# Fetching x by 16 row-indexed transfers from GpSimd in place of 4 plain transfers from SyncE

### Which function is being tuned?

```python
# x, ctx_1024: (8, 256, 256) float32
x = x + tanh(g_xattn[0]) * L0_xattn(layernorm(x), ctx, ctx)   # q * decayed running sum of k*v
x = x + tanh(g_ffn[0])   * L0_ffn(layernorm(x))               # 32 experts top 8, and 2 shared
x = x + tanh(g_xattn[1]) * L1_xattn(layernorm(x), ctx, ctx)   # windowed attention, 16 heads
x = x + tanh(g_ffn[1])   * L1_ffn(layernorm(x))               # 2 routed sources and a shared one

def layernorm(x, eps=1e-5):
    m = mean(x, axis=-1); v = var(x, axis=-1)
    return (x - m) / sqrt(v + eps)

def L0_xattn(q, k, v):            # r = 0.9 * r + k_t * v_t along the sequence, output q * r
    ...
```

### What does the change do?

SyncE no longer issues the four transfers of x. GpSimd, after the copy of the identity and ahead of the constants of the attention, writes the row numbers t*128 + p into a small integer tile and issues 16 indirect transfers, one for each tile of 128 rows of 1 KB. Each quarter's semaphore now counts four transfers, and in DRAM x lies in its plain order of rows.

```diff
--- before.py
+++ after.py
@@ -15,6 +15,7 @@
 
 F32 = mybir.dt.float32
 F16 = mybir.dt.float16
+I32 = mybir.dt.int32
 BF16 = mybir.dt.bfloat16
 ALU = mybir.AluOpType
 ACT = mybir.ActivationFunctionType
@@ -119,6 +120,7 @@
         dec, decay = decs[:, 0, :], decs[:, 1, :]
         halfs = sb("halfs", [P, NT])
         stats = sb("stats", [P, NT, 6])
+        row_of = sb("row_of", [P, NT], I32)
         mean = sb("mean", [P, NT])
         veps = sb("veps", [P, NT])
         rstd = sb("rstd", [P, NT])
@@ -200,6 +202,7 @@
 
 
         x_in = [sem(f"x_in{q}") for q in range(4)]
+        rows_named = sem("rows_named")
         ctx_loaded = [sem(f"ctx_loaded{q}") for q in range(4)]
         rows_loaded, cols_loaded, ctxT_loaded = sem("rows_loaded"), sem("cols_loaded"), sem("ctxT_loaded")
         ident_ready, consts_ready, att_consts = sem("ident_ready"), sem("consts_ready"), sem("att_consts")
@@ -295,7 +298,6 @@
             sp.dma_start(rows[:, :], rows_in.broadcast_to([P, ROWS])).then_inc(rows_loaded, 16)
             for q in range(4):
                 sp.dma_start(TM[:, 4 * q:4 * q + 4, :], ctx_in[:, 4 * q:4 * q + 4, :]).then_inc(ctx_loaded[q], 16)
-                sp.dma_start(X[:, 4 * q:4 * q + 4, :], x[:, 4 * q:4 * q + 4, :]).then_inc(x_in[q], 16)
             sp.dma_start(cols[:, :], cols_in).then_inc(cols_loaded, 16)
             for k in range(2):
                 sp.dma_start(ew_raw[:, k, :], wexp[k, :, :]).then_inc(ew_loaded[k], 16)
@@ -346,6 +348,12 @@
             nc.gpsimd.memset(halfs[:, :], -0.5)
             pool.wait_ge(ident_ready, 1)
             nc.gpsimd.tensor_copy(identb[:, :], ident[:, 0:P]).then_inc(consts_ready, 1)
+            nc.gpsimd.iota(row_of[:, :], [[P, NT]], base=0, channel_multiplier=1).then_inc(rows_named, 1)
+            pool.wait_ge(rows_named, 1)
+            for t in range(NT):
+                nc.gpsimd.indirect_dma_start(out=X[:, t, :], out_offset=None, in_=x,
+                                             in_offset=bass.IndirectOffsetOnAxis(ap=row_of[:, t:t + 1], axis=0))\
+                    .then_inc(x_in[t // 4], 16)
 
             def inverse_root(n, a=0, z=NT):
 
@@ -731,7 +739,7 @@
                                         ALU.subtract, ALU.mult).then_inc(turns[0].rows_ready, 1)
 
             def first_stats(q):
-                dve.wait_ge(x_in[q], 16)
+                dve.wait_ge(x_in[q], 4 * 16)
                 for t in range(4 * q, 4 * q + 4):
                     last = tile_stats(t)
                 return last
@@ -1609,7 +1617,7 @@
     def halves(w):
         return w.reshape(KC, P, -1).transpose(1, 0, 2).reshape(P, -1)
 
-    x = c(a["x"].reshape(NT, P, D).transpose(1, 0, 2))
+    x = c(a["x"].reshape(TOK, D))
     ctx = c(a["ctx_1024"].reshape(NT, P, D).transpose(1, 0, 2))
     ctxT = c(halves(a["ctx_1024"].reshape(TOK, D).T))
     experts = []
```

### What did one profiled run look like?

The page is one execution under the profiler, slowest core; times in us unless marked ns, Lnnn a source line. Parts: engine busy times, 40 slices in busy tenths (PEclk is TensorE's granted clock), DMA queues, the critical chain, the costliest instruction groups (busy, mean ns, idle before and its releaser), DMA issues.

```text
span 1189.5 us, 22100 instructions
## 1 busy us (share of the span) xinstructions
PE 1125.5 (95%) x8056; PEld 738.4 (62%) x8056; DVE 815.7 (69%) x1693; ACT 376.7 (32%) x566; POOL 368.9 (31%) x532
## 2 busy tenths in 40 slices
PE   4689999999999999999888999999998999999998
PEld 3355656656656566566555777777766666666665
DVE  7698777777777777777974566666665655555543
ACT  4522222222222222223134454555444222222222
POOL 7323232232332322323513356554456100000000
PEclk9699999999999999999876899999988999999999
DMA  5201111111111110110000000000000000000000
GB/s 209 98 31 44 31 42 43 43 43 29 40 43 43 43 41 32 43 43 14 1 9 1 10 11 10 1 9 9 10 10 1 1 1 19 1 18 0 18 1 18
DMA packets 10946, 33.13 MB, mean 28 GB/s; under 512 B 1680, under 2 KB 1680, under 8 KB 10768
## 3 DMA queue, kind: packets, MB, share of 16 engines
q1 hardware_dynamic: 10896, 32.45, 8.3%
HBM read 28.25 MB, written 2.10 MB: 26 GB/s over the span
## 4 chain that ended last, share of the span: by engine, by line
PE 80%; DVE 10%; POOL 3%; ACT 3%; issue 3%; DMA 1%; SPq 0%; DVEq 0%; POOLq 0%; ACTq 0%
PE ps L1219 22%; PE ps L1220 22%; PE ps L1221 22%; PE ps L1414 3%; PE ps L1411 2%; PE ps L1365 2%; DVE X L935 2%; PE ps L1362 2%; POOL TM L434 2%; PE ps L1389 1%; PE ps L1392 1%; PE ps L1391 1%; ACT sT_hi L607 1%; POOL stage L446 1%; DVE stats L688 1%
## 5 line engine op out<-in xcount | busy, mean ns | idle before, releaser
L404 POOL TENSOR_TENSOR H_lo<-prod,H_hi 128x512 f16<-128x512 f32 x136 | 157.6, 1159 | 379.7 <-DVE H_hi L817 343.6
L935 DVE SCALAR_TENSOR_TENSOR X<-ps,weight,X 128x256 f32<-128x256 f32 x544 | 224.7, 475 | 0.0
L1219 PE MATMUL ps<-hT_hi,ew_hi 128*128 128x512 f16 x544 | 207.8, 382 | 4.7 <-DVE ew_lo L802 4.0
L1220 PE MATMUL ps<-hT_lo,ew_hi 128*128 128x512 f16 x544 | 207.7, 382 | 0.0
L1221 PE MATMUL ps<-hT_hi,ew_lo 128*128 128x512 f16 x544 | 207.5, 381 | 0.0
L541 ACT ACTIVATE act_s<-ps 128x512 f32<-128x512 f32 x136 | 81.1, 597 | 360.7 <-PE ps L1221 360.7
L810 DVE SCALAR_TENSOR_TENSOR prod<-ps,act_s 128x512 f32<-128x512 f32 x136 | 94.0, 691 | 102.3 <-ACT act_s L541 98.1
L1219 PE MATMUL ps<-ew_hi,H_hi 128*128 128x256 f16 x544 | 148.8, 274 | 3.6 <-POOL H_lo L404 3.6
L1220 PE MATMUL ps<-ew_lo,H_hi 128*128 128x256 f16 x544 | 148.9, 274 | 0.0
L1221 PE MATMUL ps<-ew_hi,H_lo 128*128 128x256 f16 x544 | 148.9, 274 | 0.0
L661 ACT ACTIVATE act_s<-ps,cols 128x512 f32<-128x512 f32 x96 | 65.9, 687 | 175.2 <-PE ps L1221 175.0
(11 more groups left out here) (221 smaller groups left out, 2225.6 us busy)
## 6 DMA issues: line engine op xcount, KB each, us to landing
ew_raw<-in_wexp SPq DMA_DIRECT2D x34, 384.0 KB, 3.0
pc_raw<-in_wrest SPq DMA_DIRECT2D x16, 480.0 KB, 3.2
TM<-in_ctx SPq DMA_DIRECT2D x4, 512.0 KB, 8.3
X<-in_x SPq DMA_DIRECT2D x4, 512.0 KB, 9.0
TM<-in_ctxT SPq DMA_DIRECT2D x1, 2048.0 KB, 7.8
out_x<-X SPq DMA_DIRECT2D x4, 512.0 KB, 2.6
qa<-H_hi SPq DMA_DIRECT2D x24, 64.0 KB, 2.0
rows<-in_rows SPq DMA_DIRECT2D x1, 658.0 KB, 4.4
```

Source lines behind the costliest of these rows:

```text
L404: nc.gpsimd.tensor_tensor(H_lo[:, u % 4, :], prod[:, u % 2, :], H_hi[:, u % 4, :], ALU.subtract)\
L935: last = nc.vector.scalar_tensor_tensor(X[:, tile, :], ps[:, 4 + 2 * (u % 2) + t // 2, (t % 2) * D:(t % 2) * D + D], of, X[:, tile, :], AL ...
L1219: nc.tensor.matmul(o, a_hi, b_hi, start=start, stop=False, **kw)
L1220: nc.tensor.matmul(o, a_hi, b_lo, start=False, stop=False, **kw)
```

### How fast was the old version?

| what | value |
|---|---|
| median time of 2 executions | 1193.17 us (1190.96 to 1195.38) |
| span of the profiled execution, first to last instruction | 1189.5 us |
| PE, TensorE matmuls, busy | 1125.5 us (95%) |
| DVE, VectorE, busy | 815.7 us (69%) |
| ACT, ScalarE, busy | 376.7 us (32%) |
| POOL, GpSimd, busy | 368.9 us (31%) |
| PE busy in 0 to 10, 10 to 20, 20 to 30, 30 to 40 us | 1.39, 10.00, 0.78, 1.97 us |
| DVE busy in the same stretches | 4.41, 8.21, 9.69, 9.83 us |
| POOL busy in the same stretches | 8.77, 6.53, 7.37, 6.43 us |

### What happened to the run time?

Run time went up by 1.7%.

| | before | after |
|---|---|---|
| median, 2 executions each | 1193.17 us | 1209.36 us (1207.78 to 1210.94) |
| ratio in that pair | | 1.0173, 95% interval 1.0098 to 1.0247 |
| the same pair timed again, 5 rounds | 1190.75 us | 1209.51 us, ratio 1.0178 (1.0140 to 1.0216) |
| span of the profiled execution | 1189.5 us | 1205.9 us (its own time 1207.78) |

A forecast was written before the change was run, and what follows sets the result against it. The prediction took the serial chain of the first 35 us, through GpSimd's first inverse root, to bound the change, with TensorE 95% busy behind it: 1193.2 + 17.5, about 1211 us (1.5% slower); its alternatives ran from 1194 to 1220 us.

The forecast's parts named there:

- what stands ahead of the constants pushes the root: First 35 us: GpSimd, in order, has no slack, so work before the attention's constants delays the first inverse root, by 17.5 us.
- The price of an issue: GpSimd's time for one row-indexed transfer: estimated 1.1 us, between SyncE's 0.43 us and the inverse root's 1.65 us.
- the 17.6 us of the sum: GpSimd's estimated time for all 16 indexed issues at 1.1 us each, ahead of the attention's constants.
- the transfer of x stops mattering: Head of kernel: eighth tile asked for at 11.2 us, landing some 2 us later, long before the root at 32.
- the rest shifts whole: From first mix (16.75 us) to staged rows (33.83 us): a serial chain, all moved later by the root's 17.5 us.
- descriptors are written beside GpSimd's own program: Strongest way to no loss: each issue costs GpSimd some 0.1 us, time stays at 1194 us; no chance given.
- an issue costs what it does on SyncE: Low price for GpSimd's issues, 0.43 us each: delay 7 us, kernel 1200 us; no chance given.
- The loss above 2%: Strongest way there: each GpSimd issue costs the root's 1.65 us, 26.4 us for 16, kernel 1220 us; no chance given.

### Why was the prediction right?

**The main cause.** GpSimd executes its program in order, and 16 row-indexed transfers of 1.25 us each (0.95 us of issue, 0.30 us between two) stand ahead of 12 us of constants and of the first inverse root. The root started at 34.8 us in place of 14.8, and the kernel ended 1.8% later, about 21 us (17 to 26). Five kernels bear it out within their intervals; each time is the ratio's excess times the kernel before on the same chip.

| kernel | second quarter of x read at | first inverse root later by | kernel slower by (95%) |
|---|---|---|---|
| 4 plain transfers from GpSimd | 14.0 us | 3.2 us | 2.7 us (-0.4 to 5.7) |
| 16 indexed, constants behind the last root | 17.1 us | 7.7 us | 9.5 us (5.5 to 13.6) |
| 8 indexed and 2 plain from SyncE | 17.4 us | 10.0 us | 9.2 us (6.1 to 12.4) |
| transfers of before, 19 fills on GpSimd | 11.4 us | 18.7 us | 18.8 us (11.1 to 26.7) |
| the change | 17.2 us | 20.0 us | 21.2 us (16.7 to 25.7) |

The loss goes with the start of the root and not with the arrival of x: with x at its old time and GpSimd held by zero fills the kernel was 18.8 us slower, and of three kernels in which x arrived at 17.1 to 17.4 us two lost under 10 us and one 21. The traces are finer than the times: VectorE's fourth product of the expert layer (66.93 us before) was later by 2.6, 7.6, 8.9, 16.6 and 17.6 us, in the order of the table. The intervals of the last two rows overlap widely (by medians they lost 23.1 and 18.8 us), so the times do not rank them. The other order of x in DRAM, which came with the change, is also in the kernel of the first row and cost at most what that row lost.

**That what stands ahead of the constants pushes the root: right.** The prediction said that GpSimd had no slack and read this from the root's row, as a start 0.43 us after VectorE's variance. That is a slip: the variance was written by 14.71 us, the root started at 14.79, and the 0.43 us are GpSimd's idle time before it. It had that much slack. But VectorE was late through GpSimd itself: a step that takes 0.17 us elsewhere took 1.21 us there and ended at 13.86, as GpSimd's select ended at 13.84 (1.62 us, 17.07 and 17.05, with four plain transfers from GpSimd). Without that the variance would have been there about 1.0 us sooner (an estimate), before the constants ended at 14.36. By this estimate GpSimd's constants held the root even before the change, and not the arrival of x, through which the chain of waits runs there. After the change no idle time was left before it, and VectorE waited 15.48 us for it.

**The price of an issue: too low.** No row of before had one, and the prediction put 1.1 us between SyncE's 0.43 us and the root's own 1.65. It measured 1.25 us (0.95 and 0.30), so the 17.6 us of the sum were 20.3, and the root moved by 20.0 us, not 17.5. That 1.1 us came this near is luck in part: the two bounds lie a factor of four apart, and nothing between them spoke for 1.1. The forecast loss of 1.5% lies inside the interval of the measured 1.8%, and the medians were 1211 forecast and 1209.4 measured; there a second miss helped, as about 2 us that the prediction did not expect were given back further down. The Trainium skill, in "DMA: Bandwidth & Descriptors", section "Issuing engines are not separate DMA queues", says that issuing from several engines at once saves only the time on the sequencer, and that this is usually small beside the transfer. For one transfer the trace agrees: an issue held GpSimd for 0.95 us, and the data landed a median of 5.1 us after its start. But the transfers overlap and the issues do not, so 16 of them add up to 20 us of an engine that had something urgent to do next.

**That the transfer of x stops mattering: right, with a wrong time.** The prediction had the eighth tile some 2 us after its issue, at 13 us. It was issued at 11.51 us, and VectorE could start on it only at 17.2. There was room for that since the root did not start until 34.8 us. The margin over the issues alone is smaller: the variance was ready at 19.7 us, and they ended at 22.5. With the constants moved behind the last root the first one started at 22.48 us, as the last issue ended, and still did not wait for x. ctx did land sooner, as forecast (ScalarE began its last square at 12.69 us in place of 15.05), and that gave nothing back.

**That the rest shifts whole: right to within 2 us.** The first mix moved from 16.75 to 36.74 us (20.0) and the staged rows from 33.83 to 53.27 (19.4). The 0.6 us between are a VectorE step that took 1.19 us before and 0.63 after; both times it ended as an addition of GpSimd did (21.73 and 21.69, 41.16 and 41.13 us). In the first expert matmuls TensorE's granted clock rose from its lower level (1.2 GHz) to the upper (2.4 GHz) sooner after they began (before it was 0.50 of full speed up to 45 us and 1.00 from 46 on, after 0.50 up to 62 and 1.00 from 63 on): the rows below are the matmuls in which that happened, first of the kernel before, then of the changed one (TensorE's timeline).

```profile
41.78 0.63 PE L1219 MATMUL ps<-hT_hi,ew_hi 128*128 128x512 f16 x1
...
45.62 0.52 PE L1219 MATMUL ps<-hT_hi,ew_hi 128*128 128x512 f16 x1
45.97 0.38 PE L1220 MATMUL ps<-hT_lo,ew_hi 128*128 128x512 f16 x1
```
```profile
61.22 0.63 PE L1227 MATMUL ps<-hT_hi,ew_hi 128*128 128x512 f16 x1
...
62.08 0.57 PE L1229 MATMUL ps<-hT_hi,ew_lo 128*128 128x512 f16 x1
62.48 0.38 PE L1227 MATMUL ps<-hT_hi,ew_hi 128*128 128x512 f16 x1
```

The twelve matmuls up to the next transposes took 4.6 us before (41.78 to 46.40) and 3.2 us after (61.22 to 64.42), so 1.4 us came back, and VectorE's first product of the expert layer was 18.0 us late (51.04 to 69.06). By the fourth product the delay was 17.6 us, the 17.5 of the forecast, but as 20.0 less 2.4: two misses that cancelled. Why the clock rose sooner was not tried; the times cannot tell 18 us of loss from 20.

**The rivals it named.** That descriptors are written beside GpSimd's own program at 0.1 us an issue is refuted by the 0.95 us rows. That an issue costs what it does on SyncE, 0.43 us, which gave 1200 us, is refuted by the same rows. The loss above 2% needed 1.5 us an issue; the rows have 1.25, and the measured ratio is 1.0178, though its interval reaches 1.0216.

### What carries over to other kernels?

An issue on GpSimd took its time like real work: 16 indexed ones held it for 20 us while the data itself was there in time. Before moving transfers to GpSimd, look up what it does next that somebody waits for, and how much idle time stands before that; here it was 0.43 us. Where the chain of waits names a transfer, look whether a step behind it is longer than elsewhere: here one of VectorE's ended with GpSimd's select, and by our estimate GpSimd was the limit. If the issues have to be there, take what is not urgent from between them and the urgent step (moving 12 us of constants behind the last urgent step brought the loss from 21 to 9.5 us), or use few plain transfers, which for the same bytes held GpSimd for 3.2 us.

### What did the runs show of the hardware that was not expected?

A plain transfer of 512 rows of 1 KB took 0.80 us of GpSimd, an indexed one of 128 rows 0.95 us and 0.30 us more before the next. The first indexed one took 1.20 us. What the price would be for more or fewer rows of one kind was not tried.

Some small steps of VectorE ended together with a GpSimd instruction that ran beside them: a 128x8 operation took 1.21 us (to 13.86) beside a select that ended at 13.84, 1.62 us (to 17.07) beside one that ended at 17.05, and 0.17 us where GpSimd only issued transfers. No run was made to try this by itself.

The Trainium skill, in "DMA: Bandwidth & Descriptors", section "SWDGE vs HWDGE vs iDMA", says that transfers issued from GpSimd have their descriptors computed in software there, while those of SyncE are made by hardware; the traces agree as far as they go: the 2.10 MB of x move from the queue of kind hardware_dynamic to one of kind software_dynamic, and a plain quarter of x took 0.80 us of GpSimd, where before it took 0.43 to 0.65 us of SyncE's queue. The plain quarters from GpSimd also landed later, a median of 11.7 us after their issue against 9.0 from SyncE before. That need not come from GpSimd: with half of the transfers indexed, the two plain quarters from SyncE took 11.7 us as well. In both of these kernels x lay in DRAM in rows of 1 KB, in runs of 4 KB before, and the transfers were issued in another order; which of this counts is not shown.
